# One scale operation, eight batches, two additions on another engine, fewer dummy products and new orders in a transformer layer

**Profile.** The page is one execution under the profiler, slowest core; times in us unless marked ns, Lnnn a source line. Parts: engine busy times, 40 slices in busy tenths (PEclk is TensorE's granted clock), DMA queues, the critical chain, the costliest instruction groups (busy, mean ns, idle before and its releaser), DMA issues.

```text
span 121.5 us, 3267 instructions; the slowest of 8 cores (120.2 to 121.5 us)
## 1 busy us (share of the span) xinstructions
PE 109.9 (90%) x1043; PEld 75.3 (62%) x1043; DVE 91.1 (75%) x259; ACT 80.8 (67%) x167; POOL 64.9 (53%) x168
## 2 busy tenths in 40 slices
PE   1999999988999998999999999999999999999910
PEld 0348976775655545565555555565864699999800
DVE  2669977579799999799998679681635687628872
ACT  4057673427997272869999999999998515536500
POOL 7535899767989452703622820632468057531750
PEclk9999999999999999999999999999999999999995
DMA  3992578224345362355134323032000000000022
GB/s 96 194 304 44 159 227 254 78 71 108 81 118 156 98 185 53 76 137 143 15 119 151 80 79 87 6 86 63 33 0 0 5 3 0 0 5 0 3 92 86
DMA packets 10240, 10.61 MB, mean 87 GB/s; under 512 B 1743, under 2 KB 8750, under 8 KB 10222
## 3 DMA queue, kind: packets, MB, share of 16 engines
q1 hardware_dynamic: 9838, 9.59, 29.1%
q0 software_dynamic: 384, 0.79, 2.2%
HBM read 4.99 MB, written 0.52 MB: 45 GB/s over the span
## 4 chain that ended last, share of the span: by engine, by line
PE 68%; DVE 7%; DMA 6%; SPq 6%; issue 5%; ACT 4%; POOL 0%; DVEq 0%
PE psum L1280 12%; PE psum L1358 12%; PE psum L1399 11%; PE psum L1378 11%; PE psum L1291 11%; SPq L751 5%; DMA wp_raw<-in_wk 5%; PE psum L1255 3%; PE psum L1429 3%; ACT probs L1166 2%; DMA q_stack<-max_t 2%; DVE hid_b L1076 1%; PE psum L1407 1%; DVE junk L1002 1%; PE psum L1365 1%
## 5 line engine op out<-in xcount | busy, mean ns | idle before, releaser
L1002 DVE CUSTOM_DVE_ANT_0 junk<-psum,mask 128x256 bf16<-128x256 f32 (+1 forms) x64 | 49.3, 816 | 7.4 <-PE psum L1358 5.9
L1166 ACT ACTIVATE probs<-psum 128x512 f32<-128x512 f32 x64 | 34.9, 658 | 3.0 <-PE psum L1378 3.0
L1358 PE MATMUL psum<-k_stack,q_stack 96*128 96x512 bf16 (+1 forms) x96 | 24.4, 346 | 1.2 <-DVE row_max L1002 0.9
L1378 PE MATMUL psum<-q_stack,k_stack 99*128 99x256 bf16 (+3 forms) x192 | 22.9, 246 | 0.9 <-DMA q_stack<-max_t 0.4
L1378 PEld LDWEIGHTS psum<-q_stack,k_stack 99*128 99x128 bf16 x192 | 15.1, 97 | 9.2 <-issue 1.6
L835 POOL TENSOR_TENSOR rstd<-moments,neg_half 128x1 f32<-128x1 f32 (+1 forms) x16 | 9.6, 599 | 15.1 <-DVE moments L935 15.0
L1399 PE MATMUL psum<-probs,v_all 128*32 128x256 f32 (+2 forms) x320 | 16.9, 340 | 0.0
L1399 PEld LDWEIGHTS psum<-probs,v_all 128*32 128x32 f32 x320 | 9.3, 109 | 6.2 <-issue 2.2
L884 POOL CAST max_part<-row_max 128x4 bf16<-128x4 f32 (+2 forms) x14 | 2.6, 187 | 19.4 <-DVE row_max L1002 19.4
L1358 PEld LDWEIGHTS psum<-k_stack,q_stack 96*128 96x128 bf16 x96 | 6.8, 97 | 8.4 <-DVE row_max L1002 3.2
L900 POOL TENSOR_SCALAR_AFFINE_SELECT probs<-probs 128x256 f32<-128x256 f32 x24 | 9.2, 414 | 5.1 <-ACT probs L1166 5.1
(11 more groups left out here) (146 smaller groups left out, 220.0 us busy)
## 6 DMA issues: line engine op xcount, KB each, us to landing
k_stack<-part_k SPq DMA_DIRECT2D x24, 128.0 KB, 2.5
x_in<-in_x_keys SPq DMA_DIRECT2D x4, 256.0 KB, 4.6
q_stack<-part_q POOLq DMA_DIRECT2D x12, 64.0 KB, 2.5
q_stack<-part_q SPq DMA_DIRECT2D x12, 64.0 KB, 2.0
w_int<-in_wg SPq DMA_DIRECT2D x4, 192.0 KB, 2.4
w_int<-in_wu SPq DMA_DIRECT2D x4, 192.0 KB, 2.4
w_int<-in_wd SPq DMA_DIRECT2D x6, 128.0 KB, 2.5
x<-in_x_own SPq DMA_DIRECT2D x2, 256.0 KB, 3.0
```

Of the source, the lines that this page charges most:

```text
L1002: nc.vector.tensor_tensor_reduce(out=junk[:, at % 2, 0:n], in0=scores, in1=mask[:, S - n:], scale=1.0, scalar=MASKED, op0=ALU.add, op1=ALU ...
L1166: nc.scalar.activation(prob_unit(X, g, q, hh)[:, 0:columns(X, q)], banks("st", *a)[0][:, 0:columns(X, q)], ACT.Exp, scale=HD ** -0.5)\
L1358: ins = nc.tensor.matmul(bank[half][:, 0:width], q_stack[0:TERM_ROWS, X, h, t * P:(t + 1) * P], k_stack[0:TERM_ROWS, half, h, 0:width], st ...
L1378: ins = nc.tensor.matmul(to[:, at:at + n], k_stack[0:SCORE_ROWS, j // KT, g * GROUP + h, (j % KT) * P:(j % KT + 1) * P], q_stack[0:SCORE_R ...
```

**Timings so far.**

- median of 3 runs: 123.3 us
- the profiled execution's own time: 123.22 us
- its span, slowest core: 121.5 us
- spans of the 8 cores: 120.2 to 121.5 us
- PE / DVE / ACT / POOL busy: 109.9 / 91.1 / 80.8 / 64.9 us
- shares of the chain that ended last: PE 68%, DVE 7%, DMA 6%, SP's queue 6%, issue 5%, ACT 4%
- granted TensorE clock, 0 to 111 us: 1.00

**Reference program.**

```python
def attention(x):                       # x: layernorm(x)
    q, k, v = (x @ W + b for each of the 16 heads)
    scores = q @ k.T / sqrt(16), causal
    return concat(softmax(scores) @ v) @ W_o.T + b_o
def ffn(x):
    h = silu(x @ wg.T) * (x @ wu.T)     # wg, wu, wd: int32 / 127
    return h @ wd.T
x = x + layernorm(attention(layernorm(x)))
x = x + layernorm(ffn(layernorm(x)))
```

**Modification.**

- Half 1's first LayerNorm has one POOL operation for the reciprocal deviations of its four tiles, in place of two for two tiles each; both normalisations of that half wait for it.
- Half 1 has eight batches of two heads. Before, its last two batches had one head each (heads 14 and 15).
- The last additions of half 0 (residual plus normalised output, `ln4_add`) are made by DVE, not POOL.
- The dummy products behind half 0's second transposition are 3 (before: 4), those behind half 1's transpositions are 6 (before: 10).
- `plan()` gets other estimated durations and another `URGENCY` table, all of whose values differ, so every engine's order can differ. The table is left out here.

```diff
 BATCH_HEADS = ([range(0, 2), range(2, 4), *(range(h, h + 4) for h in range(4, H, 4))],
-               [*(range(h, h + 2) for h in range(0, H - 2, 2)), range(H - 2, H - 1), range(H - 1, H)])
+               [range(h, h + 2) for h in range(0, H, 2)])
...
-WARM_BETWEEN = (1, 4, 10, 3, 2)
+WARM_BETWEEN = (1, 3, 6, 3, 2)
...
-            add(("ln1_scale", *k), "gpsimd", (1200 if shifted("ln1", X) else 800) if X else 680, ("ln1_stat", *k), ("ln1_scale", X, 0) if i else None)
-            add(("ln1_norm", *k), "vector", 660, ("ln1_scale", *k), ("ln1_norm", X, 0) if i else None)
+            if X == 0 or i:
+                add(("ln1_scale", *k), "gpsimd", 800 if X else 700, ("ln1_stat", *k), ("ln1_scale", X, 0) if i and X == 0 else None)
...
+            add(("ln1_norm", X, i), "vector", 660, ("ln1_scale", X, 1 if X else i), ("ln1_norm", X, 0) if i else None)
...
-                    if k != "ln3":
+                    if k == "ln2":
                         add((k + "_add", X, i), "gpsimd", 715, (k + "_norm", X, i), ("x1_load", X))
+                    elif k == "ln4":
+                        add((k + "_add", X, i), "vector", 400, (k + "_norm", X, i))
...
-    add(("warm", 2), "tensor", 1296, ("T", 1, 1))
+    add(("warm", 2), "tensor", 0, ("T", 1, 1))
...
+                    at = (k, X, i[0])
+                    cols = slice(0, KT) if k == "ln1" and X == 1 else ln_parts(k, i)[0]
...
+                    pool.wait_ge(*moments_of(*at))
+                    nc.gpsimd.tensor_tensor(rstd[:, X, n, cols], moments[:, X, n, cols, 1], neg_half[:, cols], ALU.pow)\
+                      .then_inc(rstd_done[at], 1)
...
-                elif kind == "ln4_add":
-                    X, t = a
-                    pool.wait_ge(y_norm[X], t + 1)
-                    nc.gpsimd.tensor_tensor(attn[:, X, t], attn[:, X, t], x1[:, X, t], ALU.add).then_inc(y_done[X], 1)
...
-                    dve.wait_ge(rstd_done["ln1", X, i], 1)
+                    dve.wait_ge(rstd_done["ln1", X, 1 if X else i], 1)
...
                     dve.wait_ge(y_norm[X], t + 1)
-                    nc.vector.scalar_tensor_tensor(attn[:, X, t], attn[:, X, t], ln_scalars("ln2", X, t)["bias"], x1[:, X, t],
-                                                   ALU.add, ALU.add).then_inc(y_done[X], 1)
+                    if X:
...
+                    else:
+                        ins = nc.vector.tensor_tensor(attn[:, X, t], attn[:, X, t], x1[:, X, t], ALU.add)
+                    ins.then_inc(y_done[X], 1)
```

More of the change, by code:

```diff
@@ L180, in tasks @@
     last = ("begin",)
-    for name, wire in ((("x_load", 0, 0), 720), (("x_load", 0, 1), 720), (("wp_load", 0), 3300), (("wp_load", 1), 1060), (("wp_load", 2), 690), (("small",), 100),
-                       (("x_load", 1, 0), 800), (("x_load", 1, 1), 720)):
+    for name, wire in ((("x_load", 0, 0), 630), (("x_load", 0, 1), 650), (("wp_load", 0), 2400), (("wp_load", 1), 1050), (("wp_load", 2), 750), (("small",), 100),
+                       (("x_load", 1, 0), 1000), (("x_load", 1, 1), 700)):
         add(name, "sync", 500 if name != ("small",) else 1000, last, wire=wire)
@@ L186, in tasks @@
     for n in range(3):
-        add(("w_high", n), "scalar", 585, ("wp_load", n), ("w_high", n - 1) if n else None)
+        add(("w_high", n), "scalar", 585, ("wp_load", n), ("w_high", n - 1) if n else None, ("T_hi", 0, 1) if n == 1 else None)
         add(("w_split", n), "vector", 610, ("w_high", n), ("w_split", n - 1) if n else None)
@@ L192, in tasks @@
             add(("ln1_stat", *k), "vector", 1050, ("x_load", X, i), ("ln1_stat", X, 0) if i else None)
-            add(("ln1_scale", *k), "gpsimd", (1200 if shifted("ln1", X) else 800) if X else 680, ("ln1_stat", *k), ("ln1_scale", X, 0) if i else None)
-            add(("ln1_norm", *k), "vector", 660, ("ln1_scale", *k), ("ln1_norm", X, 0) if i else None)
+            if X == 0 or i:
+                add(("ln1_scale", *k), "gpsimd", 800 if X else 700, ("ln1_stat", *k), ("ln1_scale", X, 0) if i and X == 0 else None)
         for i in range(2):
-            add(("T", X, i), "tensor", 435 if X else 880 - 330 * i, ("ln1_norm", X, i))
+            add(("ln1_norm", X, i), "vector", 660, ("ln1_scale", X, 1 if X else i), ("ln1_norm", X, 0) if i else None)
+        for i in range(2):
+            add(("T", X, i), "tensor", 435 if X else 820 - 150 * i, ("ln1_norm", X, i))
             if X == 0:
@@ L425 @@
 LANDING = {"x_load": 1900, "wp_load": 1900, "small": 1900, "ones": 1300, "x1_load": 1800, "wo_load": 1800, "w_load": 1800, "stack": 1450, "shift": 1300, "store": 1350}
-EARLY = {("T_lo", "KQ"): 800, ("KQ", "KQ_p0"): (740, 0), ("w_split", "KQ"): 400, (("w_high", 1), "KQ"): 1200, (("w_split", 1), "KQ"): 1500,
+EARLY = {("ln1_norm", "T"): 300, ("T_hi", "KQ"): 120, ("T_lo", "KQ"): 800, ("KQ", "KQ_p0"): (740, 0), ("w_split", "KQ"): 400, (("w_high", 1), "KQ"): 1200, (("w_split", 1), "KQ"): 1500,
          ("own_hi", "KQ"): 1200, ("own_lo", "KQ"): 1700, ("wvt_low", "attn"): 700, ("xt_lo", "gu"): 800,
@@ L434 @@
 URGENCY = {
[L435 to L450, removed]
@@ L451 @@
-    ("stack", 1, 1, 2, 1): 6039, ("V", 1): -3578, ("V_out", 1): 35652, "bo_lo": 9299, "wo_hi": -67258, "wo_lo": -64582, ("max0", 0,
[11 rows of a table removed]
-    ("turn", 0, 0): -2008, ("turn_out", 0, 0): 11798, ("shift", 0, 0): 4276, ("split", 0, 1): -44866, ("turn", 0, 1): 68,
-    ("turn_out", 0, 1): 5270, ("shift", 0, 1): 165903, ("split", 0, 2): 26951, ("turn", 0, 2): 22186, ("turn_out", 0, 2): 90543,
-    ("shift", 0, 2): 17455, ("split", 0, 3): -7461, ("turn_out", 0, 3): 898, ("shift", 0, 3): 298, ("split", 0, 4): -5031, ("turn",
@@ L466 @@
[L466 to L469, removed]
@@ L470 @@
-    ("turn_out", 1, 5): -977, ("shift", 1, 5): 261, ("split", 1, 6): -74565, ("turn", 1, 6): -294, ("turn_out", 1, 6): -447,
-    ("shift", 1, 6): -23678, ("split", 1, 7): 610, ("turn", 1, 7): 60714, ("turn_out", 1, 7): -649, ("shift", 1, 7): 1465, ("split",
[4 rows of a table removed]
-    -1137, ("pv", 1, 3): 1850, ("pv_out", 0, 0): 6455, ("norm", 0, 0): -1122, ("norm_out", 0, 0): -3772, ("pv_out", 0, 1): 797,
-    ("norm", 0, 1): -26170, ("norm_out", 0, 1): 1057, ("pv_out", 0, 2): 42908, ("norm_out", 0, 2): -4680, ("pv_out", 0, 3): 141,
@@ L478 @@
-    ("norm", 0, 3): 1432, ("norm_out", 0, 3): 1583, ("pv_out", 1, 0): 26286, ("norm", 1, 0): -325, ("norm_out", 1, 0): 409,
-    ("pv_out", 1, 1): 509, ("norm", 1, 1): 427, ("norm_out", 1, 1): -49447, ("norm", 1, 2): 4181, ("norm_out", 1, 2): 24, ("norm",
-    1, 3): -42106, ("norm_out", 1, 3): -44105, ("x1_load", 0): -145, ("x1_load", 1): 88, ("w_load", 1): 1844, ("w_load", 2): 46960,
-    ("w_load", 3): 20232, ("w_load", 4): -3530, ("w_load", 5): -261, ("w_load", 6): 427, ("w_load", 7): -6855, ("w_load", 8): 10222,
@@ L482 @@
-    ("w_load", 9): 5923, ("w_load", 10): -250, ("w_load", 12): 37090, ("w_load", 13): 135, ("w_square", 0): -25988, ("w_conv", 1):
-    46787, ("w_square", 1): 41118, ("w_conv", 2): 45641, ("w_square", 2): -4261, ("w_square", 3): -3193, ("w_conv", 4): -4305,
-    ("w_square", 4): -7788, ("w_conv", 5): -4739, ("w_square", 5): 13017, "wide_mark": 270, "wide_out": 5985, "wide_known": -56590,
-    "w_low": 25693, ("wvt", 0, 0): 32600, ("wvt_out", 0, 0): -768, ("wvt", 0, 1): 4899, ("wvt_out", 0, 1): -5695, ("wvt_low", 0, 1):
[6 rows of a table removed]
@@ L492 @@
-    ("prod", 0, 0): 17686, ("down0", 0): 6455, ("gu", 0, 1): -7822, ("silu", 0, 1): 518, ("prod", 0, 1): -49, ("hid_hi", 0, 1):
-    -4389, ("hid_lo", 0, 1): -22866, ("down1", 0): -12941, ("gu", 0, 2): 730, ("silu", 0, 2): 14931, ("prod", 0, 2): 67361,
-    ("hid_hi", 0, 2): 105, ("hid_lo", 0, 2): -76724, ("down2", 0): -40381, ("store", 0, 0): 15599, ("wvt", 1, 0): -977, ("wvt_out",
-    1, 0): 592, ("wvt", 1, 1): 2528, ("wvt_out", 1, 1): 1850, ("wvt_low", 1, 1): -1426, ("attn", 1): 3341, ("ln2_stat", 1, 0):
[4 rows of a table removed]
@@ L500 @@
-    1): -198, ("xt", 1): -2762, ("xt_hi", 1): 45518, ("xt_lo", 1): 75236, ("gu", 1, 0): 718, ("prod", 1, 0): 3629, ("hid_hi", 1, 0):
-    4028, ("hid_lo", 1, 0): -43, ("down0", 1): -492, ("gu", 1, 1): -7028, ("prod", 1, 1): 1733, ("hid_hi", 1, 1): -47696, ("down1",
-    1): 71101, ("gu", 1, 2): 685, ("silu", 1, 2): -67422, ("prod", 1, 2): -21, ("hid_hi", 1, 2): -990, ("hid_lo", 1, 2): -118721,
-    ("down2", 1): -20176, ("gu", 1, 3): 555, ("silu", 1, 3): 26392, ("prod", 1, 3): -1552, ("hid_hi", 1, 3): -908, ("hid_lo", 1, 3):
@@ L504 @@
-    -287, ("store", 1, 0): -110, ("store", 1, 1): -6365, ("warm", 2): -10299, ("warm", 3): -65116,
+    "begin": 6781, ("x_load", 0, 0): -471, ("x_load", 0, 1): -565, ("wp_load", 1): 10696, ("wp_load", 2): 80, "small": -4402,
+    ("x_load", 1, 0): 402, ("x_load", 1, 1): -223, ("w_high", 0): 3567, ("w_split", 0): 2359, ("w_high", 1): -13984, ("w_split", 2):
+    59104, ("ln1_stat", 0, 0): 74317, ("ln1_scale", 0, 0): -1610, ("ln1_stat", 0, 1): 1989, ("ln1_scale", 0, 1): -10382,
```

(77 more changed lines are left out.)

**After the run.** Slower: a run takes 0.57% more time than it did.

The changed kernel takes 124.54 us against 123.86 us, each the median of 23 executions taken in turns. The ratio is 1.0057 (95% interval 1.0033 to 1.0081), so the change makes the kernel slower by about 0.7 us. Ratios here leave out executions more than 1.5% above the same kernel's fastest, or with the cores of one half of the chip slowed; of the changed kernel's 23 these are 9. But for one of 134.96 us, its 23 lie between 123.56 and 129.14 us. The profiled execution took 125.27 us.

What follows compares the result with a forecast made beforehand. The prediction took PE, with 68% of the chain that ended last and busy for 109.9 of 121.5 us, as the bound. Early gain 0.5 plus tail 0.3 minus joint batch 0.3 gave 0.5 us faster: 122.8 us, range 121.0 to 124.3.

Steps and rivals of the forecast that it cites:

- One scale operation fewer frees 0.73 us of POOL; four fewer dummies free up to 0.93 us; 0.5 us of this reaches the end: Early: query-row transfers go about 0.73 us earlier on POOL, PE loses up to 0.93 us of dummies; 0.5 us gained.
- this cover: Early: the ten dummy products, 2.32 us, cover the time in which the last transfers of the first query rows land.
- DVE's last difference falls from 0.87 us towards 0.41, of which 0.3 us arrive: Tail: without POOL's additions beside it, DVE's 256-column difference on the chain gives back up to 0.46 us; 0.3 taken.
- The joint last batch costs 0.3 us: Last batch: head 14's shift goes 1.59 us later, with head 15's; ACT's weight conversions fill the hole; 0.3 us charged.
- The new orders add more spread than size: All engines' orders: they can move every transfer on SP's queue, adding more spread than size; no time charged.
- The strongest other side: Head 14's 1.59 us go straight to the last products with V, DVE's additions precede the last difference: about 124.2 us.

**Why the prediction was wrong.**

The prediction was 122.8 us (121.0 to 124.3), 0.5 us faster than the 123.3 us of the first three runs; measured was 124.54 us against 123.86, 0.6% slower, just outside the range. Below, half 1 is the second 256 rows of each core, a shift is the transfer that puts a batch's row maxima into the query stack, and the old and new orders are the lists of tasks that the engines execute before and after the change.

**The main cause.** Half 1's attention became longer by more than the tail became shorter. From half 1's second projection to the output projection behind its attention the traces have 71.56 us against 70.64, a loss of 0.92; from there to the end 22.99 against 23.44, a gain of 0.45, and 0.13 is gained ahead of it (one profiled execution of each kernel, mean of the cores). The medians of the timed executions differ by 0.68 us. Two parts stand behind it, and each is enough without the other: the joint scale operation, 1.0098 alone in the old kernel, and the new orders, 1.0170 with the eight batches alone. The three small parts (joint last batch, fewer dummies, additions on DVE) together are slightly faster, 0.9963 in the old orders. The effects do not add. In the old orders the joint scale operation is what turns a small gain into a loss: the three small parts had 123.84 us against 123.88, with it there were 124.67 us, which is the ratio of the change (1.0052 and 1.0057). With two scale operations put back, the changed kernel still took 126.08 us against 123.84, so there the new orders are enough. With all parts in place the new orders and the old ones measured the same.

**"One scale operation fewer frees 0.73 us of POOL; four fewer dummies free up to 0.93 us; 0.5 us of this reaches the end."** This step failed, and for the scale operation in its sign.
- The size: one operation for four tiles took 1.27 us on six of the eight cores (1.05 with the joint operation alone in the old kernel), where the two for two tiles took 0.73 and 0.77. It frees 0.2 to 0.5 us of POOL, not 0.73.
- The wait: the first normalisation now waits for the last statistics. With the joint operation alone in the old kernel PE waited for normalised rows on all eight cores, for 0.24 to 1.91 us, and took 7.96 us to the transpositions instead of 7.17. The prediction counted POOL's time and did not ask who waits for the first of the two results.
- The dummies: with only these taken out PE waited instead, for the query rows to land (2.32 us on one core) or for DVE, and the first score product did not come earlier (10.79 us after the first projection product, 10.63 before). The ratio was 0.9973 (0.9939 to 1.0008). The prediction had named this cover and still counted on it lifting. In the changed kernel the first score product comes 10.52 us after that product, a gain of 0.1 us, not of 0.5.

**"DVE's last difference falls from 0.87 us towards 0.41, of which 0.3 us arrive."** This step held. It took 0.44 us on every core. From the feed-forward part to DVE's last operation there are 21.05 us in the changed kernel and 20.97 with the three small parts in the old orders, against 21.49 before: 0.44 and 0.52 us. The difference and POOL's additions both read two tiles in SBUF. By the Trainium skill, "SBUF — State Buffer", section "SBUF: two separate sides", VectorE and GpSimd have one pair of ports in common, which is an exclusive lock, held for a whole instruction; a VectorE operation with two SBUF inputs takes it too, against a GpSimd operation that reads SBUF. The rows of before agree in kind: the difference took 0.87 us beside POOL's additions and 0.41 without them.

**"The joint last batch costs 0.3 us."** No cost shows: alone it had a ratio of 0.9981 (0.9955 to 1.0008). With head 14's shift 1.6 us later, ACT had other work: in the 14 us ahead of the last product with V it was busy for 97.7% and had no idle stretch over 0.15 us. The mechanism was the right one to ask about, and its charge was too large.

**"The new orders add more spread than size."** The spread came (executions of 123.56 to 129.14 us, of the kernel before 122.84 to 126.62, one above 130 us left out of each), but the step failed in taking no size. On the core with the shortest one, half 1's attention takes 70.44 to 70.83 us in the six kernels with the old orders (70.83 with all parts) and 71.19 to 71.35 in the four with the new. The loss is ahead of half 1's first product with V: 13.98 us against 13.00. There a projection waits 0.41 us for ACT's exponentials, on every core of the kernels with the new orders and on none before, and PE waits longer for shifts and for DVE's maxima. The products with V (53.98 against 54.71) and what follows them up to the output projection (3.59 against 2.93) add up to the same (57.57 and 57.64), since PE's work there has only changed places.

**What the medians hide.** The granted TensorE clock bears on the spread. Of the changed kernel's 22 executions under 130 us, 6 have one or two cores with a mean granted clock below 0.982; these took 126.20 to 129.14 us, the 16 others 123.56 to 125.96. Over all kernels with the new orders it is 15 of 44 such executions, with the old orders and fewer dummies 8 of 32, with the old orders and all dummies 0 of 71, the 57 of the kernel before among them. Four cores' traces show the fall itself: PE had waited 1.02 to 1.80 us for a transfer, and 0.5 to 1.0 us after the wait the clock was 0.50 (1.2 GHz) for 3.4 us. (The means of these four cores are 0.976 to 0.984, so the count above misses some.) With the new orders and the eight batches alone, the two cores where this happened needed 74.31 us for half 1's attention, three with the same slow issue of a transfer and no fall 72.40 to 72.57, and three without the slow issue 71.35 to 71.41. So fewer dummies, and the new orders, both come with falls of the clock that the kernel before did not have; the prediction gave that no price.

The strongest other side was given as the late shift of head 14 and badly placed additions. Neither happened; its time, 124.2 us, was near by coincidence.

**What stays open.** Which move within the new orders puts the projection behind the exponentials, and what each of the other moves costs: no kernel had the new order of one engine alone. The table load of ScalarE ahead of the last numerators was suspected, and with it moved the kernel had 1.0091, no gain. Whether two scale operations make the changed kernel slower than one is open too: 1.0201 stands against 1.0057, but the executions of the two overlap, and its one profiled execution, 124.64 us, was the fastest of six and without a fall of the clock. Three of its six have a core below 0.982. And of the 0.8 us by which the joint scale operation slows the old orders, the traces account for about half (0.46 us ahead of the first product with V, where PE's waits for shifts grow from 0.06 to 0.64 us, and 0.16 before the transpositions, less 0.23 between them).

**What to carry to other kernels.**

Joining two operations on an engine that is off the critical path saves only a part, here 0.2 to 0.5 us of 1.5, and makes the first consumer wait for the last producer; ask who waits for the first result. Take out filler work only when what it covers has itself become shorter, else it comes back as a wait for the transfer, and in some executions the granted clock falls behind that wait; look at the clock of every core in many executions, not only at a median. And when an order is made anew for several changes at once, time the new order and the old one with every change in it: here they gave the same (1.0057 and 1.0052), while single parts gave from 0.996 to 1.020.

**What the runs showed of the hardware that was not expected.**

SP's issues of transfers usually take 0.55 to 0.74 us. In the ten kernels' profiled executions 108 of 5704 issues later than 9 us took over 0.9 us, up to 2.27, and during every one of the 108 a packet of one of two queues that the profile names "instruction" was moved. Most issues that met such a packet were not slow (881 of 989 stayed under 0.9 us). With all parts of the change in the old orders, the issue of a shift took 0.99 to 1.55 us on all eight cores, and a packet of queue 14 began to move at 30.5 to 31.9 us; with the joint scale operation alone taken back, the issue took 0.74 us on all eight, and that packet began at 25.1 to 27.2 us. On one core the slow issue cost PE a wait of 0.81 us. The two queues moved 9 and 8 packets, 0.15 and 0.07 MB, in the whole kernel. So an operation of another engine, put elsewhere or left out, can move the moment at which such a packet meets an issue on the path.

By the Trainium skill, "Runtime: NRT & Kernel Launch", section "Instruction fetch mechanics", each engine's sequencer fetches its instructions by a DMA queue of its own, in blocks of 16 KiB, and the cost of crossing a block is mostly hidden. The size of queue 8's packets agrees (0.15 MB in 9). The slow issues at the time of a packet differ from "mostly hidden" by 0.2 to 1.7 us each, if the one causes the other. That they coincide is shown; that the fetch is the cause was not tested by itself.

The granted TensorE clock can fall on one core alone, in the middle of a kernel. In these ten kernels it was 0.50 for 3.4 us on four of 80 cores between 5 and 115 us, each time 0.5 to 1.0 us after PE had waited 1.02 to 1.80 us for a transfer. A wait of 2.32 us, with the dummies alone taken out, was followed by no fall, so such a wait is not enough.
